# Attention and expert layer on one core: additions moved to VectorE, loads cut into pieces, the guard woven into the last rows

## The chip, the core and the metric

The kernel runs on one NeuronCore of a Trainium2 chip. The core has TensorE (PE, matrix products), VectorE (DVE), ScalarE (ACT), GpSimd (POOL), and SyncE (SP), which here only issues transfers. 16 DMA engines carry the transfers of all queues. The metric is the device time of one execution in microseconds (us); lower is better.

## The reference

There are 32 batches of 100 rows with 128 features, and for each a context of 1444 rows. All is float32.

```python
x = x + xattn(layernorm(x), ctx)     # 16 heads of width 8, softmax over 1444 positions, output projection wo, bias bo
y = layernorm(x)
assign = argmax(y @ centroids.T)     # one of 8 experts for each row
xn = layernorm(y) * ln_g[e] + ln_b[e]
h = relu(xn @ W1[e] + b1[e])         # 128 -> 512
x = x + (y + h @ W2[e] + b2[e])      # 512 -> 128
```

A row belongs to exactly one expert, so only that expert's product is computed for it.

## The kernel before

**Attention loop.** One batch follows another, `B` = 32. A batch is cut into `UNITS` = 16 units of three score tiles. PE makes the scores (L1166), ACT the exponentials (L558), PE weighs the values with them (L1205). Scores run two units ahead (`AHEAD`), so the first scores of batch b+1 are made at the end of batch b. Between the units, in slots (`SLOT`), stand the small jobs of neighbouring batches on one PSUM bank: keys `K0`..`K2` and values `V0`..`V2` of the next batch, its queries `Q`, and for the batch before `OT`, `OX`, `O` (output), `R0`, `R1`, `R2` (routing). The order of all engines is written out by hand.

**Operands of the scores.** Keys and queries are split into three bfloat16 parts, by DVE (L680, L689, L696) and POOL (L309, `last_part`). SP then lays them out by transfers within SBUF: six for the queries (`query_operand`, L456) and six for the keys (`first_key_operand`, L451; `key_operand`, L441), once for each half of the context. PE takes the second half's operands in unit 8. SP also brings the context in three slices (`context`, L434), each once the values made from the last content are done. All of these go through SP in order, so a transfer that SP issues late makes all behind it late.

**Constants.** `consts` is a list of loads, issued in ranges: `ROW_LOADS` by SP ahead of batch 0 (among them "x1", the activations of 28 batches in one load of 1400 KB), `LATE_LOADS` ahead of batch 29, `EXPERT_LOADS` ("w2", 2048 KB, and "b2", 512 KB) after the pads.

**Routing.** For every batch DVE normalizes the rows (`row_norm`), PE makes logits and ranks, DVE finds each row's place (`slot_i`), and POOL scatters the rows into `y_dram`, sorted by expert, in a region of `REGION` rows each (`store_rows`, L353, an indirect DMA). A stored row holds 128 normalized values, 128 values to be added at the end, and the row's number. After batch 30 SP writes eight blocks of pad rows behind the experts' rows (`store_pads`, L505); POOL's last two scatters must wait for these (`pads_stored`).

**The guard.** POOL sums each batch's softmax denominators and their inverses (`check_sums`). At the end DVE judges them (`judge_sums`), PE turns the verdict into one row, and DVE raises `flag` (`raise_flag`). With the flag up, a slower and safer path repeats the attention; in these runs it is not taken.

**Expert stage.** `expert_table` makes a table of 32 tiles of 128 rows: expert and first row. Eight slots (`TB`) form a ring. SP's `tile` loads a tile's rows (L533) and weights (L536), once the store of the tile eight before has landed (`out_stored`). For odd slots of the later rounds ACT loads the weights (`weights`, L604). PE turns the rows (L1345), DVE scales and shifts them from PSUM into SBUF (`affine`, L1054), PE multiplies (L1355), ACT applies the relu (L597), PE multiplies again (L1369), DVE adds b2 (`finish`, L1065), POOL adds the rows' second half (L411) and scatters the result into the output (L414, an indirect DMA). There are four result buffers (`OB`).

## Time and profile before

| | us |
|---|---|
| median of 3 runs (lowest, highest) | 903.29 (901.69, 903.32) |
| the profiled execution | 903.2 |
| its span, first to last instruction | 901.4 |
| PE busy (share of span) | 842.8 (93%) |
| ACT busy | 609.6 (68%) |
| DVE busy | 525.1 (58%) |
| POOL busy | 293.7 (33%) |

By stage: the loads and the first batch's keys until about 19 us, the attention loop until 788, the last rows until 807, the expert stage until 894, and the last stores' landing until 901. All times of the trace below count from the start of the span. A share of busy time is a mean over these stages, which have different limits, so each must be read for itself: which engine runs without idle time there, and what the others wait for.

### The profile page before, as it was taken

The numbers are of one execution on the slowest core, as the hardware profiler recorded it, in microseconds if no ns is written. First come the engines' busy times: TensorE is split into PE (matmuls) and PEld (weight loads), VectorE is DVE, ScalarE is ACT, GpSimd is POOL, SyncE is SP. The second block draws the span as 40 slices with busy tenths as digits, with TensorE's granted clock in tenths as the row PEclk, the third lists the DMA queues.
The fourth block names the chain that finished last, engine by engine and source line by source line (L and its number), as shares of the span: only waits on it lengthen the run. The fifth ranks groups of instructions, "written<-read, shape, count | busy, mean of one in ns | idle before, by whom it ended". The sixth has DMA issues, their size and how long they took to land.

```text
span 901.4 us, 38836 instructions
## 1 busy us (share of the span) xinstructions
PE 842.8 (93%) x14337; PEld 560.6 (62%) x14338; DVE 525.1 (58%) x1637; ACT 609.6 (68%) x643; POOL 293.7 (33%) x524
## 2 busy tenths in 40 slices
PE   5889999999999999999999999999999999929893
PEld 3556666666666666666666666666666666618793
DVE  6346666666666666666666666666666666342231
ACT  1667777777777777777777777777777777804452
POOL 3222233333223333333222333332233332223664
PEclk9899999999999999999999999999999999968997
DMA  7655666666556666655556666655666665847760
GB/s 175 147 135 142 140 148 145 141 150 136 138 132 141 146 147 137 148 132 138 134 135 145 147 142 145 149 134 137 132 143 147 145 140 132 204 150 212 201 184 27
DMA packets 145327, 130.78 MB, mean 145 GB/s; under 512 B 66754, under 2 KB 131341, under 8 KB 145164
## 3 DMA queue, kind: packets, MB, share of 16 engines
q1 hardware_dynamic: 138900, 121.53, 57.7%
q0 software_dynamic: 3136, 5.08, 2.1%
q10 hardware_dynamic: 3256, 3.74, 1.6%
q8 instruction: 19, 0.31, 0.2%
q14 instruction: 16, 0.13, 0.0%
HBM read 41.24 MB, written 8.68 MB: 55 GB/s over the span
## 4 chain that ended last, share of the span: by engine, by line
PE 63%; DVE 12%; issue 10%; SPq 5%; DMA 4%; POOL 4%; DVEq 1%; POOLq 0%; ACT 0%; ACTq 0%
PE ps L1205 20%; PE ps L1166 15%; PE ps L1096 10%; PE ps L1115 8%; DVE arena L689 3%; POOL out_x L414 2%; PE ps L1129 2%; PE ps L1122 1%; DVE arena L696 1%; PE ps L1107 1%; DVE arena L710 1%; POOL arena L411 1%; DVE y_s L770 1%; SPq L429 1%; PE ps L1147 1%
## 5 line engine op out<-in xcount | busy, mean ns | idle before, releaser
L558 ACT ACTIVATE arena<-ps 128x1200 f32<-128x1200 f32 x512 | 571.5, 1169 | 213.5 <-PE ps L1166 213.3
L1205 PE MATMUL ps<-arena 128*17 128x200 f32 x6144 | 311.7, 336 | 0.0
L1205 PEld LDWEIGHTS ps<-arena 128*17 128x17 f32 x6144 | 154.4, 97 | 143.6 <-issue 79.0
L1166 PE MATMUL ps<-arena 64*128 64x100 bf16 x6144 | 193.7, 205 | 7.1 <-DMA arena<-arena 5.2
L1166 PEld LDWEIGHTS ps<-arena 64*128 64x128 bf16 x6144 | 154.5, 94 | 54.6 <-issue 25.2
L309 POOL TENSOR_TENSOR arena<-arena 128x512 bf16<-128x512 f32 (+1 forms) x96 | 108.4, 1129 | 114.8 <-DVE arena L696 114.7
L1115 PE MATMUL ps<-wv_s,arena 128*128 128x128 f32 (+1 forms) x768 | 116.2, 291 | 0.0
L680 DVE CAST arena<-ps 128x512 bf16<-128x512 f32 (+1 forms) x96 | 63.3, 659 | 90.8 <-PE ps L1096 88.9
L1096 PE MATMUL ps<-arena,wk_s 128*128 128x512 f32 (+1 forms) x192 | 106.3, 637 | 7.0 <-DMA arena<-in_ctxT 7.0
L353 POOL DMA_INDIRECT y_dram<-row,slot_i x32 | 33.9, 1061 | 210.7 <-DVE slot_i L812 193.1
L710 DVE COPY arena<-ps 128x512 f32<-128x512 f32 (+1 forms) x96 | 62.1, 647 | 67.0 <-PE ps L1115 59.8
L1115 PEld LDWEIGHTS ps<-wv_s,arena 128*128 128x128 f32 (+1 forms) x768 | 92.1, 187 | 12.3 <-issue 0.7
L597 ACT ACTIVATE arena<-ps,arena 128x128 f32<-128x128 f32 x128 | 36.6, 368 | 59.7 <-PE ps L1355 59.7
L328 POOL TENSOR_TENSOR r_var<-r_mv,eps_s 100x1 f32<-100x1 f32 x32 | 6.1, 191 | 195.6 <-DVE r_mv L765 195.6
L689 DVE TENSOR_TENSOR arena<-ps,arena 128x512 f32<-128x512 f32 (+1 forms) x96 | 63.3, 659 | 5.9
L1355 PE MATMUL ps<-arena 128*128 128x128 f32 x256 | 37.6, 294 | 4.6 <-DVE arena L1054 4.6
L696 DVE CAST arena<-arena 128x512 bf16<-128x512 f32 (+1 forms) x96 | 39.9, 415 | 3.2
L414 POOL DMA_INDIRECT out_x<-arena x32 | 31.7, 992 | 28.1 <-POOL arena L411 26.1
L1096 PEld LDWEIGHTS ps<-arena,wk_s 128*128 128x128 f32 x192 | 29.5, 193 | 15.4 <-issue 4.5
L1369 PE MATMUL ps<-w_s,arena 128*128 x256 | 36.3, 287 | 2.0 <-ACT arena L597 1.9
L1355 PEld LDWEIGHTS ps<-arena 128*128 128x128 f32 x256 | 33.9, 206 | 6.3 <-DVE arena L1054 6.1
L1369 PEld LDWEIGHTS ps<-w_s,arena 128*128 128x128 f32 x256 | 32.7, 200 | 3.6 <-issue 3.6
(116 smaller groups left out, 632.3 us busy)
## 6 DMA issues: line engine op xcount, KB each, us to landing
arena<-arena SPq DMA_DIRECT2D x192, 192.0 KB, 3.7
arena<-arena SPq DMA_DIRECT2D x192, 169.0 KB
arena<-in_ctxT SPq DMA_DIRECT2D x64, 256.0 KB, 3.8
arena<-arena SPq DMA_DIRECT2D x380, 25.0 KB, 1.9
arena<-in_ctxT SPq DMA_DIRECT2D x32, 210.0 KB, 2.4
arena<-in_pack SPq DMA_DIRECT2D x20, 259.0 KB, 2.8
arena<-y_dram SPq DMA_DIRECT2D x32, 128.5 KB, 2.9
arena<-in_pack ACTq DMA_DIRECT2D x12, 259.0 KB, 3.4
```

The costliest lines, as they stand in the source:

```text
L309: nc.gpsimd.tensor_tensor(kparts[par][:, 2, m0:m0 + mn], krest[j][:, 0:mn], kparts[par][:, 1, m0:m0 + mn], ALU.subtract).then_inc(k_split, 1)
L414: nc.gpsimd.indirect_dma_start(out.rearrange("b n d -> (b n) d"), bass.IndirectOffsetOnAxis(ap=y_t[j][:, 2 * D:2 * D + 1].bitcast(I32), ax ...
L558: nc.scalar.activation(probs[u % PSLOTS], ps[:, r:r + UB, 0:4 * N], ACT.Exp, scale=SCALE)\
L680: nc.vector.tensor_copy(kparts[par][:, 0, m0:m0 + mn], ps[:, bank, 0:mn]).then_inc(k_steps, 1)
L689: nc.vector.tensor_tensor(krest[j][:, 0:mn], ps[:, bank, 0:mn], kparts[par][:, 0, m0:m0 + mn], ALU.subtract)\
L710: ins = nc.vector.tensor_copy(va[:, t0:t0 + whole, :, 0:VW - 1], ps[:, bank, 0:whole * D].rearrange("m (t p d) -> m t p d", t=whole, p=HP) ...
L1096: nc.tensor.matmul(ps[:, bank, 0:mn], wk_s[:, :], ctx_s[:, m0:m0 + mn], start=True, stop=True)\
L1115: last = nc.tensor.matmul(ps[0:mn, bank, k * D:(k + 1) * D], ctx_s[:, t * P:t * P + mn], wv_s[:, :], start=True, stop=True)
L1166: return nc.tensor.matmul(ps[:, bank, c * N:(c + 1) * N], ks[t // HT][rows, j, t % HT * P:(t % HT + 1) * P], qs[t // HT][rows, j, :], star ...
L1205: last = nc.tensor.matmul(ps[q:q + VW, O_BANK, c:c + 2 * N], va[:, t, p, :], probs[u % PSLOTS][:, k, i * 2 * N:(i + 1) * 2 * N], start=(t ...
L1355: ins = nc.tensor.matmul(ps[:, HIDDEN[j % 2] + c // 2, (c % 2) * P:(c % 2 + 1) * P], w[:, c * P:(c + 1) * P], f_x[j % 2], start=True, stop ...
L1369: last = nc.tensor.matmul(o, f_h[j % 2][:, c, :], w[:, c * D:(c + 1) * D], start=(c == 0), stop=(c == FC - 1))
```

## The change

- POOL's addition in the expert stage is gone. DVE makes two additions per tile: first b2 and the rows' second half, ahead of the wait for PE's product, then PE's result. POOL's loop is written out.
- SP issues all weight loads. The expert is the row number divided by `REGION`, which is now 4096, instead of a second look into the table. ACT issues none. `pack` has one more, empty, expert for the tiles that are not used.
- The activations of batches 4 to 31 come one batch at a time, four batches ahead, after the first half's operands.
- w2 comes in four pieces: three behind the first half's operands of batch 30's turn, the fourth and b2 behind the second half's.
- In the last rows POOL sums the checks of batch 31 and normalizes its variance ahead of the store of batch 30's rows. DVE puts the variance between the judging operations, and raises the flag behind the row normalization. PE's turn of the verdict uses another bank.

```diff
-            for b in range(B - 2, B):
-                finish_rows(b, b % 2, b // 2)
+            check_sums(B - 2)
+            row_norm(B - 2)
+            add_rows(B - 2, 0, B // 2 - 1)
+            check_sums(B - 1)
+            row_norm(B - 1)
+            store_rows(B - 2, B - 2, 0, 1)
+            add_rows(B - 1, 1, B // 2 - 1)
+            store_rows(B - 1, B - 1, 1, 1)
...
                 pool.wait_ge(f_half, k + 1)
-                nc.gpsimd.tensor_tensor(f_o[j % OB], f_o[j % OB], y_t[j][:, D:2 * D], ALU.add).then_inc(f_o_done, 1)
-                met()
-                pool.wait_ge(f_o_done, k + 1)
...
+            def activations(kb, par):
+
+                sp.dma_start(x_s[:, bass.ds(kb, 1), :], x[bass.ds(kb, 1)].rearrange("b n d -> n b d")).then_inc(x_loaded[par], 16)
+
...
                 first_key_operand(b + 1, other)
+                if more and kind != "late":
+                    activations(b + XB, 1 - other)
+                if kind == "late":
+                    load(EXPERT_LOADS, EXPERT_LOADS + 3)
...
                 key_operand(b + 1, other, 1)
+                if kind == "late":
+                    load(EXPERT_LOADS + 3, EXPERT_LOADS + 5)
...
             store_pads(1)
-            load(*EXPERT_LOADS)
...
-                if reused is None or j % 2 == 0:
-                    expert = sp.value_load(table[0:1, 0, bass.ds(k, 1)], min_val=0, max_val=E - 1)
-                    sp.dma_start(w_t[j], pack[bass.ds(expert, 1)].squeeze(0)).then_inc(w_loaded[j], 16)
+                sp.dma_start(w_t[j], pack[bass.ds(row // REGION, 1)].squeeze(0)).then_inc(w_loaded[j], 16)
...
-                link(nc.vector.tensor_scalar(s_inv_all[:, :], s_inv_all[:, :], INVERSE_MAX, None, ALU.is_le))
-                link(nc.vector.tensor_tensor(s_all[:, :], s_all[:, :], s_inv_all[:, :], ALU.mult))
+                nc.vector.tensor_scalar(s_inv_all[:, :], s_inv_all[:, :], INVERSE_MAX, None, ALU.is_le).then_inc(s_steps, 1)
+                row_variance()
+                dve.wait_ge(s_steps, 2)
+                nc.vector.tensor_tensor(s_all[:, :], s_all[:, :], s_inv_all[:, :], ALU.mult).then_inc(s_steps, 1)
+                dve.wait_ge(s_steps, 3)
...
             judge_sums()
-            row_variance()
+            row_norm(B - 1, rlink)
             raise_flag()
-            row_norm(B - 1, rlink)
...
-                dve.wait_ge(f_y_ps, k + 3)
-
                 if stores is not None:
                     dve.wait_ge(out_stored[j % OB], stores * 16)
-                nc.vector.tensor_tensor(f_o[j % OB], ps[:, 4 + j % 2, 0:D], b2_s[:, bass.ds(expert, 1), :].squeeze(1),
-                                        ALU.add).then_inc(f_half, 1)
+                nc.vector.tensor_tensor(f_o[j % OB], y_t[j][:, D:2 * D], b2_s[:, bass.ds(expert, 1), :].squeeze(1),
+                                        ALU.add).then_inc(f_o_done, 1)
+                dve.wait_ge(f_o_done, k + 1)
+                dve.wait_ge(f_y_ps, k + 3)
+                nc.vector.tensor_tensor(f_o[j % OB], f_o[j % OB], ps[:, 4 + j % 2, 0:D], ALU.add).then_inc(f_half, 1)
```

The order on POOL in the last rows, before: `s_all` and `s_inv_all` are the sums of the guard, `r_var` the variance of a batch's rows, `slot_i` their places. Rows 100 to 104 belong to batch 30, the rest to batch 31.

```order
100 L337 TENSOR_TENSOR row<-x_s,y_s 100x128 [waits row_stored0,r_norm]
101 L339 TENSOR_TENSOR y_var<-y_mv,eps_s 100x1 [waits y_var_in]
102 L341 TENSOR_TENSOR y_rstd<-y_var,half_s 100x1 [waits yp_chain]
103 L345 COPY row<-ids_s 100x1
104 L353 DMA y_dram<-row,slot_i 28800x257 [waits r_row,r_slot,r_id,pads_stored,z_done,consts_ready]
105 L316 TENSOR_TENSOR s_all<-s_all,s_sum 100x16 [waits s_limits,o_steps]
106 L317 TENSOR_TENSOR s_inv_all<-s_inv_all,s_inv 100x16
107 L328 TENSOR_TENSOR r_var<-r_mv,eps_s 100x1 [waits r_var_in]
108 L330 TENSOR_TENSOR r_rstd<-r_var,half_s 100x1 [waits rp_chain]
109 L337 TENSOR_TENSOR row<-x_s,y_s 100x128 [waits row_stored1,r_norm]
```

The same place in the changed kernel:

```order
102 L345 TENSOR_TENSOR y_rstd<-y_var,half_s 100x1 [waits yp_chain]
103 L320 TENSOR_TENSOR s_all<-s_all,s_sum 100x16 [waits s_limits,o_steps]
104 L321 TENSOR_TENSOR s_inv_all<-s_inv_all,s_inv 100x16
105 L332 TENSOR_TENSOR r_var<-r_mv,eps_s 100x1 [waits r_var_in]
106 L334 TENSOR_TENSOR r_rstd<-r_var,half_s 100x1 [waits rp_chain]
107 L349 COPY row<-ids_s 100x1
108 L357 DMA y_dram<-row,slot_i 32896x257 [waits r_row,r_slot,r_id,pads_stored,z_done,consts_ready]
109 L341 TENSOR_TENSOR row<-x_s,y_s 100x128 [waits row_stored1,r_norm]
```

The store of batch 30's rows, with its wait for the pads, has moved behind four operations of batch 31.

The order on SP in the expert stage before, for slots 5, 6 and 7 of a round (`table` is looked up by TENSOR_LOAD; `in_pack` holds the weights):

```order
291 L532 ISA [waits out_stored1]
292 L532 TENSOR_LOAD table
293 L532 ISA x2
294 L533 ISA
295 L533 DMA arena<-y_dram 128x257
296 L532 ISA [waits out_stored2]
297 L532 TENSOR_LOAD table
298 L532 ISA x2
299 L533 ISA
300 L533 DMA arena<-y_dram 128x257
301 L535 ISA
302 L535 TENSOR_LOAD table
```

And now, for slots 5 and 6:

```order
296 L543 ISA [waits out_stored1]
297 L543 TENSOR_LOAD table
298 L543 ISA x2
299 L544 ISA
300 L544 DMA arena<-y_dram 128x257
301 L545 ISA
302 L545 DMA arena<-in_pack 128x518
303 L543 ISA [waits out_stored2]
304 L543 TENSOR_LOAD table
305 L543 ISA x2
306 L544 ISA
307 L544 DMA arena<-y_dram 128x257
```

The weight load of an odd slot now stands behind its row load, and a second lookup is gone from the even ones.

The order on DVE at the end of the expert stage before, for the last two tiles (`b_s` is b2):

```order
899 L1059 TENSOR_LOAD table
900 L1059 ISA x2
901 L1065 ISA [waits out_stored2,f_y_ps]
902 L1065 TENSOR_TENSOR arena<-ps,b_s 128x128
903 L1059 TENSOR_LOAD table
904 L1059 ISA x2
905 L1065 ISA [waits out_stored3,f_y_ps]
906 L1065 TENSOR_TENSOR arena<-ps,b_s 128x128
```

And now:

```order
925 L1060 TENSOR_LOAD table
926 L1060 ISA x2
927 L1064 ISA [waits out_stored2]
928 L1064 TENSOR_TENSOR arena<-arena,b_s 128x128
929 L1068 TENSOR_TENSOR arena<-arena,ps 128x128 [waits f_y_ps,f_o_done]
930 L1060 TENSOR_LOAD table
931 L1060 ISA x2
932 L1064 ISA [waits out_stored3]
933 L1064 TENSOR_TENSOR arena<-arena,b_s 128x128
934 L1068 TENSOR_TENSOR arena<-arena,ps 128x128 [waits f_y_ps,f_o_done]
```

The new addition stands ahead of the wait for PE's product (`f_y_ps`), and behind the wait for the store of four tiles before.

## Rows read from the trace of the kernel before

**Rows 1.** Windows: window, length, busy (instructions) by engine, granted PE clock, DMA share, GB/s.
```profile
100.00:700.00 600.00, 596.35 (x10801) 382.35 (x10801) 386.80 (x1203) 447.25 (x402) 188.83 (x350) 1.00 0.62 140
...
820.00:835.00 15.00, 14.57 (x127) 13.97 (x126) 4.91 (x14) 8.42 (x31) 8.67 (x13) 1.00 0.80 238
...
870.00:872.00 2.00, 1.86 (x9) 1.86 (x10) 0.00 (x0) 0.00 (x0) 1.41 (x2) 0.58 0.92 297
```

**Rows 2.** Timeline, POOL, expert stage: start, us, engine line, tiles [idle before <-releaser].
```profile
819.37 0.46 POOL L411 TENSOR_TENSOR arena<-arena 128x128 f32<-128x128 f32 x1 [14.33 <-DVE arena L1065]
820.72 1.02 POOL L414 DMA_INDIRECT out_x<-arena  x1 [0.89 <-POOL arena L411]
...
893.29 0.99 POOL L414 DMA_INDIRECT out_x<-arena  x1 [0.85 <-DMA out_x<-arena]
```

**Rows 3.** Timeline, DVE, expert stage: scale-and-shift L1054, addition L1065.
```profile
820.07 0.41 DVE L1054 TENSOR_SCALAR arena<-ps,arena 128x128 f32<-128x128 f32 x1 [0.79 <-PE ps L1345]
...
821.96 0.41 DVE L1054 TENSOR_SCALAR arena<-ps,arena 128x128 f32<-128x128 f32 x1 [0.59 <-PE ps L1345]
...
824.87 0.29 DVE L1065 TENSOR_TENSOR arena<-ps,b_s 128x128 f32<-128x128 f32 x1 [0.60 <-PE ps L1369]
...
830.55 0.41 DVE L1054 TENSOR_SCALAR arena<-ps,arena 128x128 f32<-128x128 f32 x1 [0.70 <-DMA arena<-in_pack]
```

**Rows 4.** Timeline, SP's queue, expert stage: tiles 8, 16 and 17.
```profile
825.77 0.34 SPq L533 DMA_DIRECT2D arena<-y_dram  x1
826.96 0.34 SPq L536 DMA_DIRECT2D arena<-in_pack  x1
...
846.82 0.34 SPq L536 DMA_DIRECT2D arena<-in_pack  x1
848.00 1.56 SPq L533 DMA_DIRECT2D arena<-y_dram  x2
```

**Rows 5.** DMA issues: tiles, queue, count, KB each, median us to landing.
```profile
arena<-arena SPq DMA_DIRECT2D x192, 192.0 KB, 3.7
...
arena<-in_pack SPq DMA_DIRECT2D x20, 259.0 KB, 2.8
```

**Rows 6.** Timeline, POOL: the row store of batch 31.
```profile
803.98 1.06 POOL L353 DMA_INDIRECT y_dram<-row,slot_i  x1 [3.50 <-DVE slot_i L812]
```

**Rows 7.** Timeline, DVE: two operations of the tile table.
```profile
804.01 0.42 DVE L957 TENSOR_TENSOR t_ge<-tile_row_s,t_cum 1x256 f32<-1x256 f32 x1
...
805.10 0.41 DVE L962 TENSOR_TENSOR t_ge<-t_ge,t_skip 1x256 f32<-1x256 f32 x1
```

**Rows 8.** Timeline, SP's queue, batch 0.
```profile
28.55 6.20 SPq L429 DMA_DIRECT2D ids_s<-in_ids  x1
...
35.41 0.43 SPq L434 DMA_DIRECT2D arena<-in_ctxT  x1
```

**Rows 9.** Timeline, PE, batch 0 and the first scores of batch 1.
```profile
41.38 0.97 PE L1096 MATMUL ps<-arena,wk_s 128*128 128x420 f32 x2 [2.14 <-DMA arena<-in_ctxT]
...
49.25 0.73 PE L1166 MATMUL ps<-arena 64*128 64x100 bf16 x24 [2.84 <-DMA arena<-arena]
```

**Rows 10.** Timeline, SP's queue, end of one batch and start of the next.
```profile
723.51 3.76 SPq L441 DMA_DIRECT2D arena<-arena  x6
...
730.70 0.35 SPq L434 DMA_DIRECT2D arena<-in_ctxT  x1
```

**Rows 11.** Timeline, SP's queue: the last key operands.
```profile
770.29 4.35 SPq L441 DMA_DIRECT2D arena<-arena  x6
```

**Rows 12.** Timeline, PE: units 8 and 9 of batch 31.
```profile
779.93 0.73 PE L1166 MATMUL ps<-arena 64*128 64x100 bf16 x24
```

**Rows 13.** Timeline, POOL: the row store of batch 30.
```profile
794.67 1.06 POOL L353 DMA_INDIRECT y_dram<-row,slot_i  x1 [10.93 <-DMA y_dram<-pad_s]
```

**Rows 14.** Timeline, DVE: the guard's judgement and the last rows' variance.
```profile
796.26 0.18 DVE L818 TENSOR_SCALAR s_all<-s_all 100x16 f32<-100x16 f32 x1 [0.20 <-POOL s_inv_all L317]
...
796.98 0.17 DVE L765 BATCH_NORM_AGGREGATE r_mv<-r_stats 100x2 f32<-100x6 f32 x1
```

82 lines of the change are left out of this document (37 added, 45 removed).

## The prediction

> **What bounds the kernel now.** I read the windows first, then the timelines of single engines in the stretches where something changes. In the attention loop PE works in all but 3.7 us of 600 at full clock [rows 1]. No edit makes PE's work there shorter, so the loop can lose time but hardly gain any. Time can come from three places at its edges. The largest is the expert stage: its 32 tiles leave through POOL. The first output store starts at 820.72 and the last at 893.29, so 31 steps take 72.6 us, 2.34 each. A step of POOL is its add (0.46), 0.85 to 0.89 of idle until the store, and the store (0.99), 2.30 in sum, and its next add starts as the store ends [rows 2]. PE needs less: where the data is there, one tile follows the next after 1.89 (the scale-and-shift instruction on DVE, 820.07 and 821.96) [rows 3]. The other two places are the first batch, where PE waits for transfers twice, and the last rows.
>
> **Part 1, expert additions on DVE.** POOL loses the add. Its step becomes a wait and a store: 0.99 + at most 0.89 = 1.88, under PE's 1.89. DVE gets one more addition of 128x128, as long as the one it has (0.29) [rows 3]. It is put ahead of the wait for PE's product, where DVE stood idle 0.6 us in each tile [rows 3], so it is hidden but for perhaps 0.1 us. It now waits ahead of the product for the store of four tiles before; that store is some 1.4 us early at a step of 1.9, so I price this wait at nothing; it begins to cost when a store needs over about 5.5 us to land.
>
> What is late next? Three candidates lie close together.
> - PE: 1.89 per tile.
> - SP: it now issues every weight load, 32 where it issued 20 [rows 5]. Between a row load and a weight load lay 1.19 (825.77 to 826.96), of which some 0.45 (my estimate) looked up the expert; the expert now comes from the row number by a register operation. I estimate 0.72. From a weight load to the next row load it is 1.18 (846.82 to 848.00) [rows 4]. Sum 1.90. Odd tiles had their weights from ACT earlier; they now get them like even ones.
> - The ring of eight slots: tile k+8 can be loaded when tile k is stored. Store of tile 0 to load of tile 8: 825.77 - 820.72 = 5.05. That load to the scale-and-shift of tile 8: 830.55 - 825.77 = 4.78, less 0.47 for the shorter lookup: 4.3 [rows 3, 4]. Scale-and-shift to the end of DVE's addition, on tile 3: 825.16 - 820.07 = 5.1 [rows 3]. Then POOL's 0.9 to the store's start [rows 2]. Sum 15.35 for eight tiles, 1.92 each.
>
> So the step falls from 2.34 to about 1.9, and three things of the same size meet there. In such a case the jitter of each adds up. The transfers run at 238 GB/s in the densest window before [rows 1], and a tile's 452 KB (rows 128.5, weights 259, result 64) at 1.92 us would keep that rate for the whole stage. I take 1.97. Bounds: 1.89 (PE alone) and 2.2 (landings of loads and stores together 2 us longer: 17.4/8). Now the sum. Store 0 starts at 820.72 - 0.46 (add gone) - 0.45 (first weights asked for sooner) - 0.5 (part 4) = 819.3. Tile 8 is loaded at 824.35 and scaled at 828.65. Tile 31 is scaled 23 steps later, 874.0, and stored from 880.0 (6.0 on, as above). Before: 893.29. **Gain 13.3**, of which 12.8 belong to this part. With 1.89 it is 15.1, with 2.2 it is 8.0. What follows the last store, 8.1 us to the end of the span, stays.
>
> The other direction: does an addition on DVE that reads two operands in SBUF disturb POOL's store beside it? The trace has such a pair. While POOL issues its row store from 803.98 to 805.04 [rows 6], DVE runs a comparison of 256 elements with both inputs in SBUF in 0.42, and one of the same size with POOL idle in 0.41 [rows 7]. So I price it at nothing. The Trainium skill ("SBUF — State Buffer", section "Who interferes with whom") says that a VectorE instruction with two SBUF inputs contends with a GpSimd instruction that reads SBUF, and that the two exclude each other. The rows above show no sign of it; what it would make of the time is rival E.
>
> **Part 2, activations batch by batch.** In the first batch SP issues one load of 1400 KB. The next issue, of a small table, takes 6.20 us instead of about half a microsecond, so SP is 5.7 us late at the third slice of the context, at 35.41 [rows 8]. PE waits 2.14 us for that slice and 2.84 us for the operands issued after it [rows 9]. With the load gone, SP reaches the slice as soon as its other condition (V2's product) holds, at least the 2.1 us sooner that the first wait needs: that wait goes entirely. PE then wants the operands 2.1 sooner too, and the key parts among them cannot be issued before DVE and POOL have split the second key slice. I leave 0.5 us of wait. **Gain 2.14 + 2.84 - 0.5 = 4.5**; bounds 3 and 5. Nothing after it gives this back, since PE is the bound from there. The price is one load of 50 KB on SP in each of 28 batches. SP has 3.4 us free per batch, from 727.27 to 730.70 [rows 10], against about 0.65 of issue (my estimate, from 3.76 for six operands); the load stands behind the operands that the next scores need, and ahead of a context slice with a whole batch to land. DVE's new wait is for data loaded a batch earlier. Price nothing; at 0.65 uncovered in each batch it would be 18.
>
> **Part 3, w2 and b2 in the last batch but one.** They were not on the path before, because PE's first tile waited for its rows. So nothing is gained directly. The cost side: 1.5 MB stand in SP's queue ahead of the second-half operands of the last batch. The last of these is issued by 774.64, and PE takes them at 779.93 [rows 11, 12], 5.3 us for a landing that usually needs 3.7 [rows 5]. But w2 is issued ten microseconds before that last operand and should have drained. I take 0, bounds 0 and 3 us. The other 1 MB stands ahead of the eight pad writes. These landed at 793.83, 0.84 before POOL's store of row block 30 [rows 13]. That store is now not wanted before about 797.7, so pads may come 3.9 us later for nothing; beyond that each microsecond counts once. I take 0, bounds 0 and 2.
>
> **Part 4, the last rows.** Before, POOL's sum check of batch 31 stood behind that pad wait, and DVE's judgement started at 796.26, 0.2 late. The variance of the rows started at 796.98, behind four judging operations [rows 13, 14]. Now the check comes first, and the variance is behind two: 0.2 + 0.4 = 0.6 earlier. The flag's two small operations move behind the row normalization and cost up to 0.1. **Gain 0.5**, bounds 0 and 0.6. What is new: POOL's store of block 30 (about 2 us with its start-up) sits ahead of batch 31's last normalization on POOL. DVE needs that result some 0.3 us after I expect it; a later pad write would turn this into a wait.
>
> **Sum.** 12.8 + 0.5 + 4.5 = 17.8. The profiled execution took 903.2 us (span 901.4, 1.8 around it), which is the median of 903.29 within 0.1. Forecast: 903.2 - 17.8 = **885.4**.
>
> **The rivals.**
> A. The ring is the bound. More traffic makes loads and stores land later, the step is 2.2, and PE's gaps let the clock fall as at 870, where it was granted 0.58, near the lower of its two levels (1.2 of 2.4 GHz), for 2 us [rows 1]. For: all transfers of a tile now hang on one store. Against: at 238 GB/s tile 8's weights still landed in 3.6. Time: 903.2 - 8.0 - 4.5 = 890.7.
> B. The first batch keeps its waits in another form: the operands are bound by the splitting of the keys, or the startup's own load. Gain 2 instead of 4.5: 887.9.
> C. Faster than I think: every step at PE's 1.89 and both early waits gone entirely: 903.2 - 15.1 - 5.0 = 883.1, and below 881.5 only if the stage's slow start shrinks as well.
> D. POOL stays the bound, because the idle time before its store was not the wait for its own add but start-up that grows when stores follow each other; at 2.2 or more per tile the end is A's or up to 893.
> E. The addition and the store exclude each other: DVE's first addition of a tile waits for a whole store of POOL, 0.99 [rows 2]. The ring is then 16.3, 2.04 a tile, the gain of parts 1 and 4 falls by 23 x 0.07 to 11.7, and the time is 887.0. Against it stand the two comparisons [rows 6, 7]. (This is the rule of the Trainium skill told under part 1.)
> F. Slower than before, by one mechanism: the loads of part 2 in SP's loop. If each costs its issue (0.65) and a share of the stall seen in the first batch (6.20/28 = 0.22) on the chain that feeds PE's next scores, 28 x 0.87 = 24.4, and the kernel takes 909.8. It decides from the point where SP's free 3.4 us per batch [rows 10] are used up; nothing in the trace comes near.
>
> **How the numbers follow.** Forecast with C inside the range 0.59, A 0.17, B 0.10, D 0.05 (half of it inside), E 0.03, C below the range 0.03, F 0.02, no measurable change 0.01. The range 881.5 to 892.0 takes in the forecast, A, B, E and half of D. About 0.2% (1.8 us) is what a measurement of this kernel can tell from no change; all cases but F and the last end below 901.5: faster 0.97, same 0.01, slower 0.02.
>
> **What would show it.** Right: stores of the expert stage 1.9 to 2.05 apart, with the idle time before them put down to DVE's addition; PE over 95% busy there; SP's row and weight loads 0.7 apart; no wait of PE for a context slice near 40, under 1 us for operands near 45; loop batches as long as before; variance of the last rows 0.5 sooner against the end of PE's last products. Wrong: steps of 2.1 or more with SP waiting for stores (A) or POOL without idle time (D); a wait of PE for operands near 775 or of POOL for pads after 798 (part 3); a loop batch longer by 0.1 us or more (F).

## The result, and the profile after

| | before | after |
|---|---|---|
| median of 4 runs on one chip (lowest, highest) | 903.24 | **889.01** (886.92, 891.04) |
| ratio, 95% interval | | 0.9839 [0.9821, 0.9858] |
| the profiled execution | 903.2 | 889.87 |
| its span | 901.4 | 888.0 |

The forecast was 885.4 (881.5 to 892.0): the direction and the range hold, the gain is 14.2 us where 17.8 was forecast. To see which terms are off, the span is cut at instructions that both kernels have. The first key product of batch 0 (`K0`) begins it. Then come three products with `wo` (job `O`, for batches 1 and 30 and the last), PE's last ranking product, SP's load of the first tile's rows, and POOL's last store. The unchanged "after" kernel was profiled a second time later (run 12 below), on another occasion.

| stretch, us | before | after | after again | change | forecast |
|---|---|---|---|---|---|
| start to `K0` of batch 0 | 22.84 | 23.55 | 23.32 | +0.7, +0.5 | 0 |
| to `O` of batch 1 (first batch) | 37.99 | 34.98 | 33.59 | -3.0, -4.4 | -4.5 |
| to `O` of batch 30 (loop) | 695.15 | 697.87 | 698.18 | **+2.7, +3.0** | 0 |
| to the last `O` | 38.94 | 39.42 | 39.10 | +0.5, +0.2 | 0 |
| to the last ranks (last rows) | 6.60 | 6.42 | 6.43 | -0.2, -0.2 | -0.5 |
| to the first tile's rows | 6.10 | 6.09 | 6.11 | 0 | 0 |
| to the last store (expert stage) | 85.67 | 71.51 | 72.87 | -14.2, -12.8 | -12.8 |
| to the end of the span | 8.1 | 8.1 | 8.1 | 0 | 0 |
| sum | 901.4 | 888.0 | 887.7 | -13.4, -13.7 | -17.8 |

**Expert stage.** First the windows of the kernel after, as in [rows 1] (window, length, busy time and instructions of PE, PE's weight loads, DVE, ACT and POOL, granted PE clock, DMA share, GB/s), with one more for 45 to 50.

```profile
100.00:700.00 600.00, 593.88 (x10767) 380.93 (x10760) 385.45 (x1196) 445.38 (x399) 189.25 (x350) 1.00 0.63 142
820.00:835.00 15.00, 15.00 (x136) 14.95 (x135) 7.65 (x25) 8.90 (x32) 7.78 (x8) 1.00 0.76 217
870.00:872.00 2.00, 2.00 (x21) 2.00 (x20) 0.99 (x3) 1.14 (x4) 1.11 (x2) 1.00 0.81 225
45.00:50.00 5.00, 4.03 (x67) 2.48 (x69) 1.51 (x5) 2.23 (x2) 0.00 (x0) 0.68 0.63 168
```

PE is now busy in all 15 us of the second window. The transfers run at 217 to 225 GB/s, near the forecast's 238, and keep up. POOL's timeline of the same kernel (start, length, line, tiles, idle before and what ended it), against [rows 2]:

```profile
827.59 0.97 POOL L415 DMA_INDIRECT out_x<-arena  x1 [0.95 <-DVE arena L1068]
829.48 0.97 POOL L415 DMA_INDIRECT out_x<-arena  x1 [0.92 <-DVE arena L1068]
831.38 0.97 POOL L415 DMA_INDIRECT out_x<-arena  x1 [0.93 <-DVE arena L1068]
...
877.14 0.97 POOL L415 DMA_INDIRECT out_x<-arena  x1 [1.16 <-DVE arena L1068]
...
878.57 0.97 POOL L415 DMA_INDIRECT out_x<-arena  x1 [0.45 <-issue]
...
879.84 0.97 POOL L415 DMA_INDIRECT out_x<-arena  x1 [0.30 <-issue]
```

Stores follow each other after 1.89 and 1.90, where it was 2.34. The idle time before one has stayed at 0.92 to 0.95, but it is no longer POOL's own: at the end, where the data lies ready, two stores are 1.27 apart. So POOL has 0.6 us to spare in a tile, and rival D is out. SP's queue, against [rows 4]:

```profile
824.12 0.33 SPq L544 DMA_DIRECT2D arena<-y_dram  x1
824.68 0.33 SPq L545 DMA_DIRECT2D arena<-in_pack  x1
825.96 0.33 SPq L544 DMA_DIRECT2D arena<-y_dram  x1
826.53 0.33 SPq L545 DMA_DIRECT2D arena<-in_pack  x1
```

From a row load to its weight load it is 0.56 (forecast 0.72). From there to the next row load it is 1.28, so a pair costs at most 1.84, below PE's step. The ring's first term, from store 0 at 819.95 to the load of tile 8 at 824.12, is 4.17 instead of 5.05. Rival A is out.

**First batch.** SP's queue after, against [rows 8], and PE's row for the operands, against [rows 9]:

```profile
27.71 0.34 SPq L429 DMA_DIRECT2D ids_s<-in_ids  x1
28.10 0.36 SPq L429 DMA_DIRECT2D pad_s<-in_pad_row  x1
31.66 0.35 SPq L434 DMA_DIRECT2D arena<-in_ctxT  x1
32.12 4.90 SPq L456 DMA_DIRECT2D arena<-arena  x6
37.06 4.35 SPq L451 DMA_DIRECT2D arena<-arena  x6
```

```profile
39.13 0.97 PE L1098 MATMUL ps<-arena,wk_s 128*128 128x420 f32 x2
...
45.97 0.22 PE L1168 MATMUL ps<-arena 64*128 64x100 bf16 x2 [1.83 <-DMA arena<-arena]
```

The 6.20 us behind the large load are gone, the context slice is asked for at 31.66 instead of 35.41, and PE takes it at 39.13 without a wait. But 1.83 us of the second wait is left, and after it the clock falls, to 0.68 over 45 to 50. The same stretch from the first scores of batch 1 to the next `O` takes 12.56 here and 11.58 before. What is left of the second wait is no wait for the splitting of the keys: SP issues the twelve operands without a stop from 32.12 to 41.41, the last of them begins at 40.30, and by the trace it lands at 45.92, just before PE goes on at 45.97.

**Loop.** Here is what the forecast had at nothing. DVE, before and then after, in one batch each:

```profile
712.35 0.29 DVE L773 BATCH_NORM_STATS2 y_stats<-y_s 100x6 f32<-100x128 f32 x1
712.79 0.29 DVE L632 BATCH_NORM_STATS2 x_stats<-x_s 100x6 f32 x1
713.30 0.69 DVE L710 COPY arena<-ps 128x512 f32<-128x512 f32 x1 [0.22 <-DVE x_stats L632]
714.03 0.18 DVE L777 BATCH_NORM_AGGREGATE y_mv<-y_stats 100x2 f32<-100x6 f32 x1
714.04 0.06 DVE L719 MEMSET credit<- 1x1 f32 x1
```

```profile
712.69 0.29 DVE L773 BATCH_NORM_STATS2 y_stats<-y_s 100x6 f32<-100x128 f32 x1
713.23 0.29 DVE L632 BATCH_NORM_STATS2 x_stats<-x_s 100x6 f32 x1 [0.24 <-DVE y_stats L773]
713.74 0.69 DVE L710 COPY arena<-ps 128x512 f32<-128x512 f32 x1 [0.22 <-DVE x_stats L632]
714.48 0.18 DVE L777 BATCH_NORM_AGGREGATE y_mv<-y_stats 100x2 f32<-100x6 f32 x1
714.49 0.06 DVE L719 MEMSET credit<- 1x1 f32 x1
```

Between the statistics of y and of x there are now 0.54 instead of 0.44 us. PE, before and then after, at the same place (L1147 and L1149 are `R0`, the transposing of y):

```profile
712.87 1.21 PE L1205 MATMUL ps<-arena 128*17 128x200 f32 x24
714.16 0.30 PE L1147 MATMUL ps<-ident_s,y_s 100*128 100x100 f32 x1
```

```profile
711.91 1.21 PE L1207 MATMUL ps<-arena 128*17 128x200 f32 x24
713.28 0.31 PE L1149 MATMUL ps<-ident_s,y_s 100*128 100x100 f32 x1 [0.17 <-DVE credit L719]
```

(The second pair is from the second profile of the changed kernel.) `R0` needs the PSUM bank that the value copy L710 frees, which DVE tells by the credit L719. Before, it began 0.12 us after the credit and 0.08 after PE's product ended: nothing was to spare. Three lines name the new work. It is, on DVE's queue, the register operation for the wait (L630), and the idle time ahead of x's statistics, 7.1 us in 28 batches where it was 4.4. First the register operation, then x's statistics before and after (busy us, mean ns | idle us before them, what ended most of it):

```profile
L630 DVEq FUSED_REGOPS  x28: 46/55/64, 63.4 to 713.0; - x28
```

```profile
L632 DVE BATCH_NORM_STATS2 x_stats<-x_s 100x6 f32 x28 | 8.3, 295 | 4.4 <-DVE y_stats L773 2.3
```

```profile
L632 DVE BATCH_NORM_STATS2 x_stats<-x_s 100x6 f32 x28 | 8.3, 295 | 7.1 <-DVE y_stats L773 7.1
```

The load is not what ends this idle time, since its length is the same in every batch (from the start of y's statistics to the credit 1.79 to 1.83 us, before 1.70 to 1.72). The wait itself costs, as run 1 shows.

**Last rows.** DVE after, against [rows 14]:

```profile
796.93 0.29 DVE L760 BATCH_NORM_STATS2 r_stats<-x_s 100x6 f32<-100x128 f32 x1
797.26 0.17 DVE L818 TENSOR_SCALAR s_all<-s_all 100x16 f32<-100x16 f32 x1
797.47 0.17 DVE L819 TENSOR_SCALAR s_inv_all<-s_inv_all 100x16 f32<-100x16 f32 x1
797.55 0.17 DVE L765 BATCH_NORM_AGGREGATE r_mv<-r_stats 100x2 f32<-100x6 f32 x1
```

The gap from the end of the statistics to the variance is 0.33 instead of 0.92, the 0.6 of the forecast. Only 0.2 arrives at the ranks. From the last `O` to the statistics it takes 1.11 instead of 0.85, since PE's clock had already fallen (0.93 over 790 to 795, where before it was 1.00, and 0.50 in the microsecond from the last `O` on, where it was 0.65). And one operation near the end took 0.29 instead of 0.17 (last section). Run 11, the same code here, bears the first out: the clock was 1.00 up to the last `O` and 0.84 in the microsecond behind it, that way took 0.82, and the last rows 6.14, 0.46 less than before.

### The profile page after: what moved, and what is told of

Same layout as the page of the kernel before. It is cut to its first block, busy times and chain, and to the rows that moved or that the text cites. A ratio compares the mean times of both kernels' runs of the same rounds, so it can differ in the third digit from the quotient of the medians.

```text
span 888.0 us, 38737 instructions
## 1 busy us (share of the span) xinstructions
PE 838.4 (94%) x14337; PEld 558.4 (63%) x14338; DVE 534.7 (60%) x1669; ACT 610.1 (69%) x642; POOL 279.3 (31%) x492
## 4 chain that ended last, share of the span: by engine, by line
PE 73%; DVE 12%; issue 8%; DMA 3%; SPq 2%; DVEq 1%; ACT 1%; POOL 0%; ACTq 0%; POOLq 0%
PE ps L1207 22%; PE ps L1168 16%; PE ps L1098 10%; PE ps L1117 8%; PE ps L1356 3%; PE ps L1370 3%; DVE arena L689 3%; PE ps L1131 2%; DMA arena<-arena 2%; PE ps L1124 2%; PE ps L1109 1%; DVE arena L696 1%; DVE arena L710 1%; SPq L456 1%; DVE y_stats L773 1%
## 5 line engine op out<-in xcount | busy, mean ns | idle before, releaser
L710 DVE COPY arena<-ps 128x512 f32<-128x512 f32 (+1 forms) x96 | 62.1, 647 | 66.6 <-PE ps L1117 59.5
L1098 PEld LDWEIGHTS ps<-arena,wk_s 128*128 128x128 f32 x192 | 29.3, 192 | 13.7 <-issue 5.5
```

The costliest lines, as they stand in the source:

```text
L710: ins = nc.vector.tensor_copy(va[:, t0:t0 + whole, :, 0:VW - 1], ps[:, bank, 0:whole * D].rearrange("m (t p d) -> m t p d", t=whole, p=HP) ...
L1098: nc.tensor.matmul(ps[:, bank, 0:mn], wk_s[:, :], ctx_s[:, m0:m0 + mn], start=True, stop=True)\
```

## The experiments

Each kernel was timed in five rounds beside the kernel before. The ratio is to that one; the stretches are those of the table above, each from one profiled execution. All the runs that start from the kernel before (3, 6 and 10) also have the new `REGION` of 4096 and POOL's loop written out.

| run | time, us | ratio [95%] | first batch | loop | last rows | expert stage |
|---|---|---|---|---|---|---|
| 1 wait moved | 885.46 | 0.9809 [0.9786, 0.9832] | 33.05 | 695.51 | 6.51 | 71.63 |
| 2 x in one load | 889.53 | 0.9845 [0.9827, 0.9864] | 37.74 | 695.42 | 6.45 | 71.62 |
| 3 expert stage only | 892.04 | 0.9872 [0.9849, 0.9895] | 37.86 | 695.53 | 6.71 | 73.31 |
| 4 w2 after the pads | 888.57 | 0.9835 [0.9815, 0.9855] | 32.74 | 698.00 | 6.43 | 72.22 |
| 5 last rows as before | 892.77 | 0.9876 [0.9857, 0.9894] | 33.58 | 697.75 | 8.58 | 72.26 |
| 6 additions only | 895.1 | 0.9891 [0.9872, 0.9911] | 37.90 | 694.97 | 10.96 | 73.57 |
| 7 a small delay | 888.68 | 0.9819 [0.9801, 0.9837] | 33.14 | 698.34 | 6.42 | 71.63 |
| 8 three moves | 885.64 | 0.9803 [0.9781, 0.9825] | 32.88 | 694.91 | 6.43 | 72.37 |
| 9 wait moved, w2 after the pads | 884.82 | 0.9795 [0.9777, 0.9814] | 32.88 | 694.87 | 6.38 | 72.23 |
| 10 additions, POOL's order | 893.81 | 0.9894 [0.9875, 0.9912] | 37.77 | 695.43 | 7.04 | 75.84 |
| 11 a longer delay | 891.53 | 0.9870 [0.9851, 0.9890] | 33.66 | 700.41 | 6.14 | 71.59 |
| 12 the changed kernel again | 889.53 | 0.9846 [0.9829, 0.9863] | 33.59 | 698.18 | 6.43 | 72.87 |

**Run 1, the wait moved.** Of the changed kernel, DVE's wait alone moves, from between the two statistics to ahead of the taking of the third value slice.

```diff
-                if turn is not None:
-                    dve.wait_ge(x_loaded[turn], kb * 8 - (16 + 8 * turn))
...
+                if ahead and kind != "first":
+                    dve.wait_ge(x_loaded[other], (b + 3) * 8 - (16 + 8 * other))
                 take_values(b, 2, job(b, "V2", kind))
```

> The changed kernel with one edit: DVE's wait for the batch's activations stands ahead of take_values(b, 2), where DVE is idle 1.5 us, instead of between the two statistics. My theory: that one extra register instruction and wait lengthen every loop batch by 0.09 us, since the value copy behind it frees the bank for which PE's R0 job waits. Then PE's waits at the R0 turn fall from 24.3 us to about 17 (15.4 + 1.0 before the change), the O job of batch 30 comes 2.4 us sooner, and the time is 2.5 us under the changed kernel: 886.5. Rival, SP's 28 small loads are what slows the loop: no difference, 889.0.

The loop falls to 695.51, within 0.4 of before, with the same loads of x in the same places. (The eight profiles without a wait at that place spread from 694.87 to 695.54.) So neither the transfers nor SP cost anything that shows: the place of the wait did. The loop shows this; by the time alone, the interval still overlaps both of the changed kernel's.

**Run 2, x in one load.** Of the changed kernel, part 2 is undone: "x1" is one load again and DVE's wait is gone.

```diff
+                  ("x1", x_s[:, XB:B, :], x[XB:B].rearrange("b n d -> n b d")),
...
-                if more and kind != "late":
-                    activations(b + XB, 1 - other)
...
-                if turn is not None:
-                    dve.wait_ge(x_loaded[turn], kb * 8 - (16 + 8 * turn))
```

> The changed kernel with part 2 undone: one load of 28 batches in batch 0, no wait in the loop. Forecast of the prediction for part 2 (4.5 us gained): 893.5. My theory now, early gain 2.3 and loop loss 2.6: the time stays within 1 us of the changed kernel, 889 (the two waits of PE for the third context slice and the first operands are back, and the R0 waits are as before the change).

It came at 889.53, as the changed kernel. What part 2 brings in the first batch (37.74 against 33.6 to 35.0) its wait takes back for the most part in the loop (695.42 against 697.9 to 698.2). The rest lies ahead of `K0`, 22.95 against 23.3 to 23.6, and in the second profile in the expert stage. As it was put in, part 2 is worth about nothing; with the wait moved, 3 to 4 us (run 1 against this one; by the ratios 3.3, and these intervals just touch).

**Run 3, the expert stage only.** The kernel before with part 1 and nothing else: the additions as in run 6 below, and the weights by the row's number.

```diff
-                if reused is None or j % 2 == 0:
-                    expert = sp.value_load(table[0:1, 0, bass.ds(k, 1)], min_val=0, max_val=E - 1)
-                    sp.dma_start(w_t[j], pack[bass.ds(expert, 1)].squeeze(0)).then_inc(w_loaded[j], 16)
+                sp.dma_start(w_t[j], pack[bass.ds(row // REGION, 1)].squeeze(0)).then_inc(w_loaded[j], 16)
```

> The kernel before with part 1 alone. By the traces the expert stage from the first row load to the last store start fell from 85.7 to 71.5 us, so 14.2 less than before: 889.0, the same as the whole change. By the prediction's working (12.8): 890.4. If other parts carried the gain it would be above 893.

The stage is 12.4 us shorter than before, forecast 12.8. The time, 892.04, is 3 above the value by the traces and 1.6 above the one by the prediction's working, with a wide spread of its own (889.18 to 895.17).

**Run 4, w2 after the pads.** Of the changed kernel, part 3 is undone.

```diff
-                if kind == "late":
-                    load(EXPERT_LOADS, EXPERT_LOADS + 3)
...
             store_pads(1)
+            load(EXPERT_LOADS, EXPERT_LOADS + 5)
             sp.wait_ge(flag_ready, 1)
```

> The changed kernel with part 3 undone: w2 and b2 are loaded after the pads. Prediction (priced at nothing): equal, 889.0. From the traces: PE's scores of batch 31 came 0.35 us later against the rest after w2 was moved; undone, the time is 0.3 us less, 888.7. Rival, w2 ahead of the expert stage frees the queue for the pads: undone, the pads land up to 3 us later and POOL's store and the last rows wait: up to 892.

No difference in time. The stretch from `O` of batch 30 to the last is 39.00 here, 39.42 and 39.10 in the two profiles after: 0.4 and 0.1 us less here. Over all profiles that stretch is 39.04 to 39.85 in the seven with the early loads and 38.93 to 39.07 in the seven without, so they can cost up to 0.9. In return the expert stage tends to be shorter with them: 71.51, 71.59, 71.62, 71.63 and 71.63 (but 72.26 and 72.87 too), against 72.22 to 72.37 in the three changed kernels without.

**Run 5, the last rows as before.** Of the changed kernel, part 4's order on POOL and DVE is undone.

```diff
-            check_sums(B - 2)
-            row_norm(B - 2)
-            add_rows(B - 2, 0, B // 2 - 1)
-            check_sums(B - 1)
-            row_norm(B - 1)
-            store_rows(B - 2, B - 2, 0, 1)
-            add_rows(B - 1, 1, B // 2 - 1)
-            store_rows(B - 1, B - 1, 1, 1)
+            for b in range(B - 2, B):
+                check_sums(b)
+                row_norm(b)
+                add_rows(b, b % 2, b // 2)
+                store_rows(b, b, b % 2, 1)
...
-                row_variance()
...
             judge_sums()
+            row_variance()
```

> The changed kernel with part 4 alone undone: the order of POOL and of DVE in the last rows is the old one. The prediction's own term says 0.5 us: in the changed kernel the variance follows its statistics after 0.33 us, before after 0.92, so the gap goes back to about 0.9. But the time from the last product of the loop (O) to the ranks was 6.60 before and 6.42 in the changed kernel, a difference of 0.2. What I expect: from the last O to the ranks 6.6, and a time 0.2 longer than the changed kernel's 889.0, so 889.2, within its spread. Rival: with 1 MB of weights ahead of the pad writes the sum check of batch 31 stands behind a pad wait that is now later, and the ranks come 1 to 2 us later: 890.5.

The rival came, by its mechanism. POOL in run 5:

```profile
795.73 1.06 POOL L357 DMA_INDIRECT y_dram<-row,slot_i  x1 [13.45 <-DMA y_dram<-pad_s]
796.82 0.23 POOL L320 TENSOR_TENSOR s_all<-s_all,s_sum 100x16 f32<-100x16 f32 x1
796.99 0.22 POOL L321 TENSOR_TENSOR s_inv_all<-s_inv_all,s_inv 100x16 f32<-100x16 f32 x1
```

The store that waits for the pads begins at 795.73, 1.7 us after the last `O` (794.02). Before, it began 0.25 ahead of the last `O`, 794.67 [rows 13] against 794.92. The sum check stands behind it, DVE's judging behind that, and the variance behind the judging. The last rows take 8.58 instead of 6.42. By the ratios (0.9876 against 0.9839 and 0.9846) it is some 3 us slower, though its interval still touches both. So part 4 was worth about 2 us here, not 0.2: it takes a transfer's landing off the path, and that landing varies. The traces tell how much. In 11 of the 14 profiles the last pad write's landing is recorded. Against the last `O` it is at -1.2 before, -1.0 in run 3, -0.3 in run 4, between +0.8 and +1.8 in runs 1, 2, 5, 8, 10 and 12, +2.3 in run 9 and +3.0 in run 6.

**Run 6, additions only.** The kernel before with the addition moved from POOL to DVE, and the lookups and ACT's weight loads kept. Beside what is shown here, POOL's loop is written out and `REGION` is 4096.

```diff
-                nc.gpsimd.tensor_tensor(f_o[j % OB], f_o[j % OB], y_t[j][:, D:2 * D], ALU.add).then_inc(f_o_done, 1)
-                met()
-                pool.wait_ge(f_o_done, k + 1)
...
+                nc.vector.tensor_tensor(f_o[j % OB], y_t[j][:, D:2 * D], b2_s[:, bass.ds(expert, 1), :].squeeze(1),
+                                        ALU.add).then_inc(f_o_done, 1)
```

> The kernel before with only the addition moved from POOL to DVE (and POOL's loop unrolled); the experts are looked up in the table and the weights issued by SP and ScalarE in turn, as before. This tells which half of part 1 carries the gain. The stage from the load of the first tile's rows to the start of the last store took 85.67 us before and 73.31 with both halves on the kernel before (71.5 to 72.2 in the changed kernel). Theory: POOL's add was the bound and the weight lookups only shift the first tiles by about half a microsecond; then the stage takes 73 to 74 and the time is 892 to 893. Rival: SP's 1.9 per pair and ScalarE's share of the weights matter too; then a tile costs 2.0 to 2.1, the stage takes 76 to 79 and the time is 894 to 897. A third outcome: SP with only half the weight loads has more room, and the stage is shorter than 73.3, the time 889 to 891.

The stage is 73.57, so the addition alone carries nearly all of the gain; with SP issuing all weights it is 73.31, no difference that two single profiles can tell. The time is in the band of the rival, for another reason, and the last rows show it. POOL in run 6, and what DVE waited for:

```profile
798.75 1.06 POOL L354 DMA_INDIRECT y_dram<-row,slot_i  x1 [15.19 <-DMA y_dram<-pad_s]
799.84 0.23 POOL L317 TENSOR_TENSOR s_all<-s_all,s_sum 100x16 f32<-100x16 f32 x1
...
800.34 0.17 DVE L815 TENSOR_SCALAR s_all<-s_all 100x16 f32<-100x16 f32 x1 [4.07 <-POOL s_inv_all L318]
```

Here the store that waits for the pads begins 3.9 us after the last `O`, and the last rows take 10.96. The instructions of that stretch are those of the kernel before and of run 3, where the same store began 0.13 ahead of the last `O`; run 3 has the new `REGION` too, so that alone doesn't make the pads late. All five times are high (893.8 to 897.08), but only one execution was profiled, and what makes the landing late isn't shown.

**Run 7, a small delay.** The changed kernel with one memset of one element on DVE, right behind the wait.

```diff
                     dve.wait_ge(x_loaded[turn], kb * 8 - (16 + 8 * turn))
+                    nc.vector.memset(credit[0:1, 11:12], 0.0)
```

> The changed kernel with one extra instruction on DVE right behind the wait for the activations: a memset of one element that nothing reads. Theory: DVE's work between the statistics of y and those of x stands on the path of the loop, because the value copy and the credit behind it release PE's next product; every delay put there comes out at the end. A memset of one element should take about 0.05 us, so some 0.05 us for each of 28 batches: 1.4 us, with the stretch from O of batch 1 to O of batch 30 at 699.3 instead of 697.9 and the time 890.4 (889.7 to 891.3). Rival: the 0.1 us per batch of the changed kernel comes from the load of x itself (transfers in memory or SP), and DVE has room at this place; then the loop stays at 697.9 and the time at 889.0.

The memset takes 0.06, but the way from the statistics of y to the credit grew only by 0.016 each time, since it lies in idle time that is there. The loop grew by 0.5 against the first profile and 0.2 against run 12. The time, 888.68, is below the theory's 889.7 to 891.3 and next to the rival's 889.0. The dose was too small to decide, so run 11 took a larger one.

**Run 8, three moves.** The changed kernel with the wait ahead of the splitting of the second key slice, the load of x at the end of SP's batch, and w2 and b2 after the pads (as in run 4).

```diff
-                if more and kind != "late":
-                    activations(b + XB, 1 - other)
...
+                if more and kind != "late":
+                    activations(b + XB, 1 - other)
...
-                if turn is not None:
-                    dve.wait_ge(x_loaded[turn], kb * 8 - (16 + 8 * turn))
...
+                if ahead and kind != "first":
+                    dve.wait_ge(x_loaded[other], (b + 3) * 8 - (16 + 8 * other))
```

> The changed kernel with three moves: the wait for the activations stands ahead of the splitting of the second key slice, where DVE is idle anyway; SP issues the load of x at the end of its batch, behind the context slice and the operands; and w2 and b2 are loaded after the pads, as before. It should keep all that the change gives and lose what its loop costs. Theory: the first batch as with the wait moved (O of batch 1 at 56.0 to 56.3), the loop 695.2 to 695.5 instead of 697.9, the last two batches 0.3 shorter, the expert stage 71.6 to 72.2: time 884.8 (884 to 886). Rival: what x costs in the loop is not DVE's wait alone but also the load in SP's queue, then it comes out as the kernel with only the wait moved, 885.5, or the load of x at its new place delays the next row load and it is 887 or more.

Loop 694.91, a little under the expected 695.2 to 695.5, and 885.64 us in time. That is inside the theory's 884 to 886, but it is also what the first rival says (885.5), so this run doesn't tell the two apart.

**Run 9, wait moved and w2 after the pads.** The two edits of runs 1 and 4 together; the load of x stays where the change has it.

> The changed kernel with the wait for the activations moved (ahead of the taking of the third value slice, as in the first experiment) and w2 and b2 after the pads; the load of x stays at its place in SP's queue. Against the run with three moves (885.64) it tells whether the place of that load and of the wait matter further. Theory: they don't; loop 695.0 to 695.5, O of batch 30 to the last O 38.9 to 39.0, expert stage 71.5 to 72.3, time 885.3 (884.5 to 886.5). Rival: the load of x ahead of the context slice costs half a microsecond or more, 886.5.

884.82, ratio 0.9795 [0.9777, 0.9814]. This is the fastest of all, and its interval lies clear of the changed kernel's two. Against runs 1 and 8 the intervals overlap: the wait's place carries nearly all of it, and no effect of the load's place in SP's queue shows (loop 694.87 here, 694.91 in run 8).

**Run 10, additions and POOL's order.** Run 6 with part 4's order on POOL.

```diff
-            for b in range(B - 2, B):
-                finish_rows(b, b % 2, b // 2)
+            check_sums(B - 2)
+            row_norm(B - 2)
+            add_rows(B - 2, 0, B // 2 - 1)
+            check_sums(B - 1)
+            row_norm(B - 1)
+            store_rows(B - 2, B - 2, 0, 1)
+            add_rows(B - 1, 1, B // 2 - 1)
+            store_rows(B - 1, B - 1, 1, 1)
```

> The kernel before with the additions on DVE (weights by table lookup, as in the run before this one) and with part 4's order on POOL alone: the sum check and the normalization of the last rows stand ahead of the store that waits for the pads. In the run without this order the pads landed 3.9 us later than in the kernel before, POOL's sum check stood behind them and the stretch from the last product of the loop to the ranks took 10.96 us, where it was 6.60 before. Theory: what part 4 is worth is how late the pads land, and its order takes the pads off the path; then the stretch is 6.4 to 6.8 whatever the landing, the expert stage stays at 73.6, and the time is 891 (890 to 892). Rival: the pads are late because memory is busy, and the rows, the ranks' operands or the first tile's loads wait just as long; then the time stays at 895.

The last rows are 7.04 instead of 10.96, near the theory's 6.4 to 6.8, with the last pad write landing 1.8 us after the last `O`. The time, 893.81, is above the theory's 890 to 892; against run 6 it hardly moved, and by the ratio not at all (0.9894 against 0.9891). In the one profile the expert stage is 75.84 instead of 73.57, with code that is the same. That the order takes the pads off the path is seen in the trace; that this shortened the kernel is not, in this run.

**Run 11, a longer delay.** As run 7, with a memset of 256 elements into a tile that nothing reads.

```diff
                     dve.wait_ge(x_loaded[turn], kb * 8 - (16 + 8 * turn))
+                    nc.vector.memset(spare[:, :], 0.0)
```

> The changed kernel with a memset of 256 elements on DVE behind the wait for the activations, at the place where the changed kernel has its 0.1 us more of idle time than before. Its length should be 0.3 to 0.4 us, of which some 0.05 may lie in the idle time that is there. Theory: this place on DVE is on the loop's path one for one; the stretch from O of batch 1 to O of batch 30 grows by what the time from the end of the statistics of y to the start of the statistics of x grows, 28 times 0.3, 8.4 us, from 697.9 to 706.3, and the time is 897.5 (895 to 900). Rival: PE has slack against DVE there and the 2.7 us of the changed kernel come from elsewhere (the transfers of x, SP); then the loop grows by less than half of that, under 702, and the time is under 893.

By its bounds this went to the rival (the loop at 700.41, under 702, and the time at 891.53, under 893), since the dose was again misjudged. What each batch lost decides between them, and it decides for the theory. DVE in run 11:

```profile
713.22 0.29 DVE L775 BATCH_NORM_STATS2 y_stats<-y_s 100x6 f32<-100x128 f32 x1
713.71 0.27 DVE L632 MEMSET spare<- 1x256 f32 x1 [0.20 <-DVE y_stats L775]
713.91 0.23 DVE L634 BATCH_NORM_STATS2 x_stats<-x_s 100x6 f32 x1
```

The statistics of x start 0.20 after the start of a memset that takes 0.27, so the two overlap. From the start of y's statistics to that of x's it is 0.71 in the mean instead of 0.55, and of these 0.16 only 0.09 reach the credit. What counts is what reaches the credit. For that I took, from DVE's timeline, the mean over 28 batches of the time from the start of y's statistics to the start of the credit:

| | to the credit, mean | 28 x (that - before) | loop - before |
|---|---|---|---|
| before | 1.709 | | |
| run 1, wait moved | 1.702 | -0.2 | +0.4 |
| changed kernel | 1.808 | +2.8 | +2.7 |
| the same again (run 12) | 1.809 | +2.8 | +3.0 |
| run 7, small delay | 1.824 | +3.2 | +3.2 |
| run 11, longer delay | 1.897 | +5.3 | +5.3 |

The delays come out at the end of the loop one for one, to within 0.4 us, which is what the theory said; only the dose was less than I had reckoned. PE's waits between 60 and 756 say the same (what waited, for what, us, times, longest). In the changed kernel, run 7 and run 11, each in its own fence:

```profile
PE ps L1149 <- DVE credit L719: 5.7, 29, 0.5
```

```profile
PE ps L1150 <- DVE credit L720: 6.2, 29, 0.5
```

```profile
PE ps L1151 <- DVE credit L721: 8.2, 29, 0.5
```

Before, and in run 1, the view lists one such wait, of 0.5.

**Run 12, the changed kernel again.**

> The changed kernel once more, unaltered, for the spread of its start-up. In its first profile PE waited 1.83 us for the first operands of batch 1 and its clock then fell for some microseconds; in three kernels with the same start-up code the wait was 1.06 to 1.18 and the clock stayed. Theory: the wait varies from run to run with the landing of the first loads, and the fall is a matter of that; here O of batch 1 comes at 56.0 to 56.8 instead of 58.5, and the profiled execution takes 887. The loop is 697.9 again, since its 0.1 us per batch is no matter of chance. Rival: the first profile is typical of this kernel, O of batch 1 at 58.5 and 889.5.

Each side had a part of it. The first batch took 33.59 and `O` of batch 1 came at 56.91, just outside the theory's 56.0 to 56.8, with a wait of 1.66 and the clock at 1.00 over 45 to 50. But the span is 887.7, hardly under the 888.0 of the first profile, since the expert stage was 1.4 longer this time. The profiled execution took 889.53 (theory 887), which is also the median, as the rival had it. The loop, 698.18, is no matter of chance.

## Why the prediction was right, and where it was not

- **Bound.** That PE sets the loop was right, and so was "the loop can lose time but hardly gain any". It lost.
- **Part 1, expert stage: right.** Forecast 12.8; 14.2 and 12.8 in the two profiles, 12.4 alone on the kernel before (run 3). The step is (879.84 - 819.95) / 31 = 1.93, forecast 1.97. PE is the bound, at 1.89, and most of the rest is in two tiles near 845 and 847 whose weights came late. From the scaling of tile 8 to that of tile 31 a tile took 1.98 and 2.02 in the two profiles, as forecast (1.97). The end was sized wrong: from the scaling of the last tile to its store it is 5.1 in both, not 6.0 (5.9 for tile 3). In the second profile that made good what the slower tiles lost, so the exact 12.8 is partly luck. SP's pair is 1.84 instead of 1.90, and from store 0 to the load of tile 8 it is 0.9 less. Run 6 puts nearly all of the gain on POOL's addition, and shows no cost of the lookups.
- **Part 2, first batch: mechanism right, wait and gain each off.** The first wait went entirely, and 0.8 us more between the first two key products than I had counted (`K0` to the third key product 15.58 against 18.54). The second wait is 1.66 to 1.83, not 0.5, in the two profiles of this kernel, and 0.94 to 1.66 in seven others with (nearly) the same start-up code. The reason given for what is left, the splitting of the keys, was wrong: SP did not stop for it, and the last operand's landing ends the wait. The sum, 4.4 in run 12 and 4.9 in run 1, meets the forecast's 4.5, by luck: more came off ahead of the third product, and less off the second wait. In the first profile it was 3.0; 1.0 of the 1.4 between the two is the clock that fell after the wait.
- **Part 2, loop: the step that failed.** "DVE's new wait is for data loaded a batch earlier. Price nothing". I priced the wait by its data, and the SP side of the move by SP's free time. The step put the wait itself at nothing, and did not ask what stands behind it on DVE: the copy whose credit releases PE's next product, with 0.1 us or less to spare in the trace of before. 28 x 0.1 = 2.7 to 3.0 us, three quarters or more of what the forecast missed in the median (3.6). The forecast's list of signs had a "loop batch longer by 0.1 us or more", but put it down to rival F, SP's loads; runs 1, 8 and 9 show those free.
- **Part 3: within its bounds, but not nothing.** 0.1 to 0.9 in the last two batches, about as much back in the expert stage (run 4), and no difference in time. The pads: they landed later than before in all changed kernels where it is recorded (-0.3 to +2.3 against the last `O`, where it was -1.2), and the changed kernel's order hides them.
- **Part 4: right for the term it named, wrong in what mattered.** The variance came 0.6 sooner behind its statistics; 0.2 of it reached the ranks in both profiles, and 0.46 in run 11, where the clock held. The larger worth, taking the pad wait off the path, was bounded at 0.6 from one trace in which the pads happened to land in time. In runs 5 and 6 the store that waits for them begins 2.0 and 4.1 us later against the last `O`. The order is an insurance, worth 2 us in run 5's profile. (By the trace the last pad write landed at 793.76, 0.9 ahead of that store, and not at 793.83.)
- **Rivals.** A and D are out by the timelines of the stage. B's size is near what the first profile shows of the first batch (gain 3.0), though not by its mechanism, the splitting of the keys; C's 15.1 for the end was reached in no run (14.2 at most). F's 0.87 per batch was far too high, and its mechanism wrong. E is out: the two-input addition on DVE keeps its length, and 26 of the 32 lie wholly within one of POOL's stores (lines of min, median and max in ns):

```profile
L1064 DVE TENSOR_TENSOR arena<-arena,b_s x32: 291/292/294, 818.1 to 878.2; 128x128 f32<-128x128 f32 x32
...
L415 POOL DMA_INDIRECT out_x<-arena x32: 970/972/1018, 819.9 to 879.8; - x32
```

About 0.5 to 0.7 us of the missing gain lie ahead of `K0`, where no part of the change was reckoned with. Such starts spread from 22.84 to 23.62 over all profiles, of kernels with either start-up, so I don't charge it to the change.

**Open.** Why the expert stage took 73.3 to 75.8 in runs 3, 6 and 10, built on the kernel before, and 71.5 to 72.9 in all built on the changed one, isn't settled. Why the pads land late in some runs isn't either: no run changed these transfers alone. Three things beside them differ between the runs: the new `REGION` moves the experts' regions in memory in every kernel but the one before, w2's place in SP's queue differs, and SP is done issuing the last pad write between 9.7 and 7.4 us ahead of the last `O`. The three profiles where it is done earliest, 9.3 us or more ahead (before, runs 3 and 4), are the three whose pads land ahead of the last `O`; among the others none of the three sorts the landings.

## What to carry to other kernels

A wait is not free when its data is long there: ask what stands behind it on its engine and who waits for that, and put it where the engine is idle anyway. Here 0.1 us in each of 28 batches gave back two thirds or more of what the smaller loads had won, and moving one line got it back. And where one trace shows a transfer landing just in time, price the order that depends on it by the spread of that landing, not by the one value.

## What the runs showed of the hardware

- **A wait whose count is computed in a register cost about 0.1 us on DVE here, with its condition long met.** The register operation takes 0.055, and the next instruction starts 0.096 later on average (28 batches, 7.1 - 4.4 us of idle time). Moved to a place where DVE is idle (run 1), it cost the loop nothing. No run has another form of wait there, so how the 0.096 divides between the register operation and the wait is not shown.
- **The clock after a short wait.** PE's wait for the first operands of batch 1 was 0.94 to 1.66 in eight profiles, and the clock granted afterwards stayed at 1.00. It was 1.83 to 2.90 in six; in four of them the clock fell in the 5 us windows behind it (to 0.68, in run 10 to 0.70 and 0.61), and in two (2.84 before, 2.60 in run 2) it did not. The two levels are 2.4 and 1.2 GHz. A fall cost 1 us here (12.56 against 11.58, from the first scores to the next `O`), and 2.2 in run 10.
- **DVE and POOL at once.** The Trainium skill ("SBUF — State Buffer", section "Who interferes with whom") says that a VectorE instruction with two SBUF inputs and a GpSimd instruction that reads SBUF contend, and that one excludes the other. The stage's stores show no sign of it (above). In the last rows there is one: the small product L796, two inputs in SBUF, ran while POOL added rows (L341, also from SBUF), and took 0.29 instead of 0.17, ending 0.04 after POOL's addition (DVE, then POOL, of the changed kernel).

```profile
801.02 0.29 DVE L796 TENSOR_TENSOR lrank<-leq,rank_s 100x8 f32<-100x8 f32 x1
```

```profile
800.81 0.46 POOL L341 TENSOR_TENSOR row<-x_s,y_s 100x128 f32<-100x128 f32 x1
```

In the kernel before, all 32 of that operation took 0.166 to 0.168. In all ten profiles with POOL's changed order the last took 0.29 to 0.33 beside the same addition, and in runs 3, 5 and 6, whose old order keeps the two apart, 0.17. So the trace agrees with the rule where both engines do arithmetic, and does not show it for POOL's issue of an indirect store. It costs 0.12 us once.
